# Graph convolutions on one core: every 32nd row of edges fetched by one-row transfers from SyncE and ScalarE instead of an indirect gather

## What was changed

In rounds 0 to 47 of 49 the last row of each 32 is no longer gathered by GpSimd: 48 gathers fewer in each convolution. Its 128 node rows come by 128 transfers of 1 KB each: 56 issued by SyncE, eight after each of the round's first seven sets, and 72 by ScalarE. Each engine reads the beginnings in the table, eight at a time, into registers from a list of 128 numbers that it loads for each round; `lay_out` makes the list once, by shifting the source numbers. These rows get eight places of their own behind the ring, so that ScalarE may be some rounds ahead, and the table of places that TensorE reads is mended for them by three more operations on VectorE. SyncE passes the last set of a round on only when both engines' transfers have landed. In the first convolution ScalarE's rounds stand between its copies for the sort.

```diff
+                sp.dma_start(lone_t[:, :], src_rows[0:LONE_ROUNDS * SLOTS * QT, :].rearrange("(r k) n -> r k n", k=SLOTS * QT)[:, LONE, :]).then_inc(s_lone, 16)
...
+                sp.wait_ge(s_begin, 1)
+                sp.dma_start(lone_list, lone_t[:, :]).then_inc(s_kept, 16)
...
+                dve.wait_ge(s_lone, 16)
+                v.tensor_scalar(lone_t[:, :], lone_t[:, :], ROW_BITS, None, ALU.logical_shift_left).then_inc(s_begin, 1)
...
+                me.did(v.tensor_scalar(turn_n, row_n[:, :], LONE.bit_length(), LONE_SLOTS - 1, ALU.arith_shift_right, ALU.bitwise_and))
+                me.settle()
+                me.link(v.scalar_tensor_tensor(turn_n.rearrange("a (k j) -> a k j", j=QT), fed[:, :, 1:1 + QT], float(LONE), turn_n.rearrange("a (k j) -> a k j", j=QT),
+                                               ALU.is_equal, ALU.mult))
+                me.did(v.tensor_tensor(fed[:, :, 1:1 + QT], fed[:, :, 1:1 + QT], turn_n.rearrange("a (k j) -> a k j", j=QT), ALU.add))
...
+QUADRANT = 32
+LONE = SLOTS * QT - 1
+LONE_SLOTS = 8
+LONE_ROUNDS = columns_of(E_GNN) // (SLOTS * QT)
+TOGETHER = 8
+BY_SP = TOGETHER * (SLOTS - 1)
+ROW_BITS = D.bit_length() - 1
 def issue_gathers(nc, pool, table, idx, got, s_got, s_free):
     for g in range(sets_bound(E_GNN)):
         if g >= SLOTS:
             pool.wait_ge(s_free, g - SLOTS + 1)
-        for j in range(QT):
+        for j in range(QT if g % SLOTS < SLOTS - 1 else QT - 1):
...
+def octets(eng, body):
+    assert LONE_ROUNDS % LONE_SLOTS == 0
+    for h in range(LONE_SLOTS):
+        body(h, h)
+    with eng.Fori(1, LONE_ROUNDS // LONE_SLOTS - 1) as o:
+        for h in range(LONE_SLOTS):
+            body(o * LONE_SLOTS + h, h)
+    for h in range(LONE_SLOTS):
+        body(LONE_ROUNDS - LONE_SLOTS + h, h)
+class LoneRows:
+    def __init__(self, nc, eng, engine, sem, name, listed, p0, n, lone_list, table, got):
+        self.nc, self.eng, self.engine, self.listed, self.p0, self.n = nc, eng, engine, listed, p0, n
+        self.lone_list, self.got = lone_list, got
+        self.flat = table.rearrange("(a n) d -> a (n d)", a=1)
+        self.half = (n // TOGETHER + 1) // 2
+        self.s_list, self.s_pass = sem(name + "_list"), sem(name + "_pass")
+        self.s_row = [sem(name + "_row0"), sem(name + "_row1")]
+    def load_list(self, r):
+        at = slice(self.p0, self.p0 + self.n)
+        self.eng.dma_start(self.listed[0:1, at], self.lone_list[bass.ds(r, 1), at]).then_inc(self.s_list, 16)
+    def await_list(self, r):
+        self.eng.wait_ge(self.s_list, r * 16 + 16)
+        self.eng.sem_inc(self.s_pass)
+    def fetch(self, n, h):
+        at = self.p0 + n * TOGETHER
+        nodes = self.nc.values_load_multi_w_load_instructions(
+            self.listed[0:1, at:at + TOGETHER], engines=[self.engine], min_val=0, max_val=(NP - 1) * D,
+            skip_runtime_bounds_check_because="a source is a node, the list has where its row begins, and its filling is node 0")[1]
+        for p, begin in enumerate(nodes):
+            self.eng.dma_start(self.got[at + p:at + p + 1, LONE + h, :], self.flat[:, bass.ds(begin, D)]).then_inc(
+                self.s_row[n // self.half], 16)
+    def await_rows(self, r):
+        first = 16 * TOGETHER * self.half
+        for s_row, each in zip(self.s_row, (first, 16 * self.n - first)):
+            self.eng.wait_ge(s_row, r * each + each)
+def pass_on(nc, sp, freed, lone, s_got, s_rows, s_mm, s_free, s_act):
+    def step(r, h, s, has_lone):
+        g = r * SLOTS + s
         done = None
         if past(g, 2):
             done = sp.value_load(freed[0:1, bass.ds(g - 2, 1)], min_val=1, max_val=tiles_bound(E_GNN) // QT)
-        sp.wait_ge(s_got[s], i * (16 * QT) + 16 * QT)
+        each = 16 * (QT if s < SLOTS - 1 else QT - 1)
+        sp.wait_ge(s_got[s], r * each + each)
+        if s == SLOTS - 1 and has_lone:
+            sp.sem_inc(lone.s_pass)
+            lone.await_rows(r)
+            sp.wait_ge(s_act, r + 1)
         sp.sem_inc(s_rows)
         if done is not None:
             sp.wait_ge(s_mm, done)
             sp.sem_inc(s_free)
-    rounds(sp, sets_bound(E_GNN) // SLOTS, step)
+        if has_lone:
+            if s == 0:
+                lone.await_list(r)
+            if s < SLOTS - 1:
+                lone.fetch(s, h)
+            if s == SLOTS - 2 and more(r, 1, LONE_ROUNDS):
+                lone.load_list(r + 1)
+    lone.load_list(0)
+    def one_round(r, h):
+        for s in range(SLOTS):
+            step(r, h, s, True)
+    octets(sp, one_round)
+    for s in range(SLOTS):
+        step(LONE_ROUNDS, 0, s, False)
+def lone_round(act, lone, r, h, s_free, s_act):
+    lone.await_list(r)
+    if past(r, LONE_SLOTS):
+        act.wait_ge(s_free, r * SLOTS - (LONE_SLOTS - 1) * SLOTS)
+        act.sem_inc(lone.s_pass)
+    for n in range(lone.n // TOGETHER):
+        lone.fetch(n, h)
+    if more(r, 1, LONE_ROUNDS):
+        lone.load_list(r + 1)
+    lone.await_rows(r)
+    act.sem_inc(s_act)
...
-        got = ctx.enter_context(nc.sbuf_tensor(tag + "got", [P, SLOTS * QT, D], F32))
+        got = ctx.enter_context(nc.sbuf_tensor(tag + "got", [P, LONE + LONE_SLOTS, D], F32))
...
+                lone = LoneRows(nc, act, mybir.EngineType.Activation, sem, "by_act", listed, BY_SP, P - BY_SP, lone_list, table, got)
+                lone.load_list(0)
+                octets(act, lambda r, h: lone_round(act, lone, r, h, s_free, s_act))
...
+ROWS_LEAD = 8
...
+                at_round = 0
+                def rows_before(quad):
+                    nonlocal at_round
+                    while at_round < LONE_ROUNDS and at_round * SLOTS + SLOTS - 1 <= quad + ROWS_LEAD:
+                        lone_round(act, lone, at_round, at_round % LONE_SLOTS, s_free, s_act)
+                        at_round += 1
+                rows_before(0)
...
+                    rows_before(turned_at[count])
...
+                rows_before(listed_at[0])
...
+                rows_before(quads)
```

More of the change, by code:

```diff
@@ L732, in _, with lay_out @@
                 nc.tensor.matmul(moved, corner[:, :], first[:, 1:NW + 1], start=False, stop=True).then_inc(s_moved, 1)
-def lay_out(nc, c, ps, Z, deg, dinv, rstd, table, src_rows, dst_rows, idx, lo_f, win_row, feed, freed):
+def lay_out(nc, c, ps, Z, deg, dinv, rstd, table, src_rows, dst_rows, idx, lo_f, win_row, feed, freed, lone_list):
     ntb = blocks_bound(E_GNN)
@@ L777, in lay_out @@
         row_n = step_i[0:1, :]
+        turn_n = step_f[0:1, :].bitcast(I32)
         passed = sb("passed", [P, sets])
@@ L790, in lay_out @@
         s_blank, s_src, s_passed, s_sum = (sem(x) for x in ("blank", "src", "passed", "sum"))
+        lone_t = sb("lone_t", [LONE_ROUNDS, P], I32)
+        s_lone, s_begin, s_kept = (sem(x) for x in ("lone", "begin", "kept"))
         with nc.Block() as block:
@@ L801, in _ @@
                 sp.wait_ge(s_t, 16 * GROUPS)
+                sp.wait_ge(s_kept, 16)
             @block.scalar
@@ L876, in _ @@
                     dve.wait_ge(s_rowd, q + 1)
-                    me.did(v.tensor_scalar(win_row[0:1, at], ps[0:1, 3, 0:chunk], float(NW - 1), None, ALU.min))
+                    me.did(v.tensor_scalar(win_row[:, at], ps[QUADRANT:QUADRANT + 1, 3, 0:chunk], float(NW - 1), None, ALU.min))
                     me.link(v.tensor_tensor(row_of[:, :], ps[0:1, 2, 0:chunk], step_f[0:1, at], ALU.add))
@@ L953, in issue_gathers @@
                 in_offset=bass.IndirectOffsetOnAxis(ap=idx[:, g * QT + j:g * QT + j + 1], axis=0)).then_inc(s_got[g % SLOTS], 16)
-def pass_on(nc, sp, freed, s_got, s_rows, s_mm, s_free):
-    def step(g, i, s, first, last):
+def octets(eng, body):
[36 more added lines that the diff above has]
+        g = r * SLOTS + s
         done = None
@@ L974, in row_slots @@
     slots = nc.values_load_multi_w_load_instructions(
-        feed[0:1, bass.ds(at + 1, QT)], engines=[mybir.EngineType.PE], min_val=0, max_val=SLOTS * QT - 1,
-        skip_runtime_bounds_check_because="the row's number is masked to a slot")[1]
+        feed[0:1, bass.ds(at + 1, QT)], engines=[mybir.EngineType.PE], min_val=0, max_val=LONE + LONE_SLOTS - 1,
+        skip_runtime_bounds_check_because="a slot is made of masked parts of the row's number")[1]
     return needed, slots
@@ L981, with convolve @@
 COUNTED = (SR + CT * SLOTS // 2 - 1) // (CT * SLOTS // 2) * (CT * SLOTS // 2)
-def convolve(nc, c, ps, tag, table, Z, idx, lo_f, win_row, feed, freed, count):
+def convolve(nc, c, ps, tag, table, Z, idx, lo_f, win_row, feed, freed, lone_list, count):
     quads = tiles_bound(E_GNN) // QT
@@ L1004, in convolve @@
         s_step, s_rows, s_hot, s_mm, s_add, s_free = (sem(n) for n in ("step", "rows", "hot", "mm", "add", "free"))
+        listed = ctx.enter_context(nc.sbuf_tensor(tag + "listed", [1, P], I32))
+        s_act = sem("act")
         s_got = [sem(f"got{s}") for s in range(SLOTS)]
@@ L1009, in _ @@
                 nc.scalar.copy(steps, c["iota_f"][:, :]).then_inc(s_step, 1)
```

(27 more changed lines are left out.)

## What the kernel has to compute

```python
def gcn_conv(x, W, b, src, dst, num_nodes):
    loop = jnp.arange(num_nodes, dtype=src.dtype)
    src = jnp.concatenate([src, loop])
    dst = jnp.concatenate([dst, loop])
    deg = jax.ops.segment_sum(jnp.ones_like(dst, dtype=x.dtype), dst, num_segments=num_nodes)
    dinv = jnp.where(deg > 0, jax.lax.rsqrt(deg), 0.0)
    norm = dinv[src] * dinv[dst]
    xw = x @ W
    msg = xw[src] * norm[:, None]
    out = jax.ops.segment_sum(msg, dst, num_segments=num_nodes)
    return out + b
...
h = gcn_conv(emb_weight, W1, b1, src, dst, N)
h = gcn_conv(h, W2, b2, src, dst, N)
return batch_norm(h, gamma, beta)
```

## The kernel as it stood

| | |
|---|---|
| time before | 6349.3 us, median of 3 runs (6346.29 to 6353.18) |
| profiled execution | 6347.97 us, span 6346.1 us |
| busy in the span | POOL 4331.8, PE 4242.2, DVE 3314.0, ACT 642.9 us |
| 300 to 2350 us (first convolution) | POOL 1502.58, PE 1212.68, DVE 1210.62, ACT 20.38 us |
| 2520 to 4550 us (second convolution) | POOL 1413.45, PE 1264.93, DVE 1284.29, ACT 46.34 us |

### Its profile

The page is one execution under the profiler, slowest core; times in us unless marked ns, Lnnn a source line. Parts: engine busy times, 40 slices in busy tenths (PEclk is TensorE's granted clock), DMA queues, the critical chain, the costliest instruction groups (busy, mean ns, idle before and its releaser), DMA issues. The chain is left out here.

```text
span 6346.1 us, 70139 instructions
## 1 busy us (share of the span) xinstructions
PE 4242.2 (67%) x16383; PEld 3296.1 (52%) x16384; DVE 3314.0 (52%) x6625; ACT 642.9 (10%) x1568; POOL 4331.8 (68%) x4488
## 2 busy tenths in 40 slices
PE   0255555555655676556666666666789999999926
PEld 0134444334444455444444444445578888888825
DVE  4666555666665566566666666667721222222236
ACT  2000000000000010000000000000432222222214
POOL 6577777777777725777777777775047777777753
PEclk9977777888778788787787778778679999999968
DMA  3333333333333333333333333334442222222249
GB/s 113 118 109 102 103 103 105 103 104 104 103 108 108 105 90 106 105 105 105 105 105 105 105 105 105 105 105 120 137 124 60 59 75 67 59 67 72 62 171 356
DMA packets 361486, 677.25 MB, mean 107 GB/s; under 512 B 93644, under 2 KB 230611, under 8 KB 359872
## 3 DMA queue, kind: packets, MB, share of 16 engines
q0 software_dynamic: 193216, 430.42, 23.9%
q1 hardware_dynamic: 152298, 214.48, 10.0%
q10 hardware_dynamic: 15798, 30.41, 1.3%
HBM read 543.84 MB, written 132.75 MB: 107 GB/s over the span
## 5 line engine op out<-in xcount | busy, mean ns | idle before, releaser
L951 POOL DMA_INDIRECT v_got<-rows,gnn_idx x1568 | 1481.9, 945 | 631.5 <-issue 477.2
L951 POOL DMA_INDIRECT u_got<-rows,gnn_idx x1568 | 1517.2, 968 | 477.5 <-issue 477.5
L1366 PE MATMUL ps<-u_got,u_hot 128*128 x3328 | 1150.5, 507 | 834.9 <-issue 363.4
L1084 PE MATMUL ps<-v_got,v_hot 128*128 x3328 | 1138.8, 504 | 715.0 <-SPq L963 391.3
L1366 PEld LDWEIGHTS ps<-u_got,u_hot 128*128 128x128 f32 x3328 | 803.0, 252 | 1177.1 <-issue 1035.9
L1876 POOL DMA_INDIRECT a_got<-rows,ffn_idx x1122 | 1080.7, 963 | 342.0 <-issue 342.0
L1084 PEld LDWEIGHTS ps<-v_got,v_hot 128*128 128x128 f32 x3328 | 795.4, 250 | 986.8 <-issue 849.2
L1176 DVE TENSOR_TENSOR Z<-Z,ps 128x256 f32 x1664 | 698.6, 420 | 819.0 <-PE ps L1366 635.3
L1054 DVE TENSOR_TENSOR Z<-Z,ps 128x256 f32 x1664 | 698.9, 420 | 742.9 <-PE ps L1084 559.5
L1979 PE MATMUL ps<-a_xt,a_w 128*128 128x256 f32 x3136 | 703.6, 380 | 8.1 <-DMA a_b2r<-in_L_ffn_b 8.1
L1990 PE MATMUL ps<-a_w,a_hid 128*128 128x256 f32 x3136 | 700.8, 379 | 0.0
(11 more groups left out here) (402 smaller groups left out, 2860.0 us busy)
## 6 DMA issues: line engine op xcount, KB each, us to landing
made<-a_y SPq DMA_DIRECT2D x49, 1024.0 KB, 4.6
g_y<-made SPq DMA_DIRECT2D x49, 1024.0 KB, 14.0
u_got<-rows,gnn_idx POOLq DMA_INDIRECT x1568, 2.7
v_got<-rows,gnn_idx POOLq DMA_INDIRECT x1568, 2.7
a_got<-rows,ffn_idx POOLq DMA_INDIRECT x1122
places<-a_rows ACTq DMA_DIRECT2D x11, 1224.0 KB, 5.7
rows<-Z SPq DMA_DIRECT2D x7, 1792.0 KB, 12.2
rows<-Z SPq DMA_DIRECT2D x49, 256.0 KB, 2.2
```

The lines of the kernel that those rows point to most:

```text
L951: nc.gpsimd.indirect_dma_start(out=got[:, g % SLOTS * QT + j, :], out_offset=None, in_=table, in_offset=bass.IndirectOffsetOnAxis(ap=idx[: ...
L1084: m = nc.tensor.matmul(part[:, s % 2, j, :], hot[:, s % 4, j, :], got[:, bass.ds(slots[j], 1), :], start=True, stop=True)
L1366: m = nc.tensor.matmul(part[:, k % 2, j, :], hot[:, k % 4, j, :], got[:, bass.ds(slots[j], 1), :], start=True, stop=True)
```

## Timing with the edit

The edit hardly moved the run time (+0.21%).

The changed kernel takes 6373.56 us (median of 20 runs, 6339.88 to 6381.45) against 6350.01 us (6344.35 to 6353.85, 20 runs) before: ratio 1.0021, 95% interval 1.0012 to 1.0031. It is not faster, and over all runs slower by 0.2%. POOL is busy for 4232.0 us, PE 4229.3, DVE 3308.8, ACT 642.5.

What follows compares the result with a forecast made beforehand. The prediction took GpSimd's gather issue to bound both convolutions: 120 us gone, 6 us added for the layout and some 8 us for sort copies and first lists, leaving a gain of 106 us: 6243 us, range 6215 to 6480.

Steps and rivals of the forecast that it cites:

- GpSimd's issue was the pace before: Both convolutions: they run at the pace of GpSimd's gather issue, 1.27 and 1.25 us a step.
- The ceiling of the gain: Both convolutions: 48 fewer GpSimd gathers in each save 96 x 1.25 = 120 us, if the issuing engines keep pace.
- The 6 us for the layout's additions: Layout: three long one-partition operations add an estimated 6 us.
- SyncE's 56 transfers with their seven loads: SyncE's part of a round: its 56 transfers take 22 to 27 us and fit between sets.
- The step that failed: ScalarE's round: transfers, register loads and the wait for last rows total 35 us, under GpSimd's new 38.75 us.
- 72 transfers: ScalarE's round: 72 one-row transfers at an estimated 0.40 us each take 29 us.
- 9 register loads: ScalarE's round: nine loads of eight registers at an estimated 0.4 us each take 3.6 us.
- list and last rows, at the end: End of ScalarE's round: waiting for the last rows costs 2.7 us, a figure taken from the gathers.
- the way to a slower kernel: ScalarE sets the pace: at 0.63 us a transfer its round is 52 us, the kernel about 7470 us; slower 0.35.
- this meeting and for the first lists: ScalarE's rounds meeting its sort copies, plus the first lists: some 8 us added.

## Review

### Why the prediction was wrong

**The main cause.** Taking 49 of 1,568 gathers from GpSimd in each convolution (48 were meant; the last row of the 49th round holds no edges) brought nothing because ScalarE, which issues 72 one-row transfers in each of 48 rounds, needs 40.16 us for a round of them, and that is about what GpSimd needed for a round of 32 gathers before (32 x 1.25 = 40.0 us). The pace moved from one engine to another and stayed the same. The second convolution's sums took 1959.9 us against 1957.9 before. With ScalarE reading the beginnings 24 at a time instead of 8, and nothing else altered, its round fell to 36.55 us, GpSimd's 38.75 became the pace, the second convolution took 1900.0 us and the kernel 6240.44 us (0.9819 of before); with 4 at a time the round rose by 5.12 us and the second convolution by 245.3 us, 48 times as much.

**What held.** GpSimd's issue was the pace before: between two gathers it paused only 0.30 us there, waiting for nothing, and with fewer gathers and ScalarE out of the way the time fell by what those gathers had cost. The ceiling of the gain, put at 48 x 2 x 1.25 = 120 us, was right (122.5 us for the 49 that went): both convolutions together lost 117.6 us (1991.9 to 1932.2 and 1957.9 to 1900.0). The kernel then took 6240.44 us, beside a forecast of 6243 that counted on just this. The 6 us for the layout's additions were right (the first sum starts 6.0 us later). SyncE's 56 transfers with their seven loads took 26.4 us of a round, within the 22 to 27 us forecast, and fit between the sets.

**The step that failed** was ScalarE's round, put at 35 us and so "under 38.75". By terms, from the starts in the trace of the second convolution:

| term | predicted, us | measured, us |
|---|---|---|
| 72 transfers | 29 (0.40 each) | 28.2 (0.392 each, away from the loads) |
| 9 register loads | 3.6 (0.4 each) | 9.9 (1.10 each beyond a transfer's step) |
| list and last rows, at the end | 2.7 | 2.1 |
| round | 35.3 | 40.2 |

The transfer itself was well guessed from ScalarE's large stores and SyncE's small loads. The load of eight registers was the mis-sized term: it costs ScalarE 0.865 us before the next transfer starts and another 0.235 us because that transfer is slow (0.47 instead of 0.23 us). The nine loads came 6.3 us over their term; the other two terms came 1.4 us under. The 0.4 us had been taken from a pause of 0.42 us on VectorE between two groups of additions. The trace of the kernel before has that load, of eight values too, in a row of its own, and TensorE's of four values (ns min/median/max, first and last start):

```profile
L145 DVEq TENSOR_LOAD <-gnn_win x416: 593/597/630, 279.9 to 4392.2; - x139
```

```profile
L974 PEldq TENSOR_LOAD <-feed x832: 335/1006/1248, 280.3 to 4390.1; - x167
```

VectorE's load by that pause began at 2278.61 us and took 0.595 us; VectorE's last addition ran from 2278.58 to 2279.00 us, so the pause showed only the part of the load that stuck out behind it. On ScalarE the load has nothing to hide behind. With VectorE's 0.6 us a load the same sum gives a round of 37 us, with TensorE's 1.0 us one of 41: the rows at hand lay on both sides of 38.75. That the load takes ScalarE 0.83 us and slows the transfer behind it, no row of before showed.

The prediction named ScalarE as the way to a slower kernel, and a price at which its round would be 40 us, but hung it on the transfers' price (0.47 us each), not the loads'. That the round came to 40 us after all is coincidence: the transfers took 0.39. With 3.5 us of margin in 38.75, an error of 0.7 us in something done nine times a round took it all.

The Trainium skill's page "DMA: Bandwidth & Descriptors", section "Latency and other measured facts", gives a register load (`tensor_load`) a floor of about 600 ns and says that compilers unroll to spread it. The runs here agree that part of a load is fixed (0.588 us for four values, 0.828 for eight and 1.773 for twenty-four on ScalarE), but go under the floor: 0.527 us for eight values on SyncE, and 0.268 us for one value there in the kernel before:

```profile
L961 SPq TENSOR_LOAD <-freed x780: 262/268/447, 292.4 to 4386.5; - x195
```

By the page's floor, an estimate, nine loads would be 5.4 us at least and the round 37 us, a margin under 2 us.

**The first convolution's extra.** Its sums took 15.1 us longer than before, the second convolution's 2.0. In the first ScalarE also copies halves for the sort, and each copy stands behind whole rounds of transfers. VectorE waited 127.7 us for these copies in seven places, once 45.1 us, longer than one round:

```profile
1708.11 37.14 ACTq L1020 DMA_DIRECT2D u_got<-rows  x72
1745.28 0.27 ACTq L1007 DMA_DIRECT2D u_listed<-lone_list  x1
1746.34 0.58 ACT L1527 COPY u_upper<-ps 128x512 f32<-128x512 f32 x1 [119.96 <-DMA u_got<-rows]
1746.96 0.69 DVE L1313 TENSOR_TENSOR u_X<-ps,u_upper 128x512 f32<-128x512 f32 x1 [45.06 <-ACT u_upper L1527]
```

ScalarE first works through 72 transfers, and only then makes the copy for which VectorE has waited 45 us. GpSimd, whose ring was full meanwhile, stood still for 34.8 us of it. The prediction allowed some 8 us for this meeting and for the first lists. It too goes back to ScalarE's pace: with the shorter round (24 beginnings a load) the waits fell to 13.8 us and the first convolution took 1932.2 us. With the change undone in the first convolution alone its sums took 1992.4 us again and the kernel 6343.96 us.

**What stays open.** Why the changed kernel's runs fall into two groups some 30 us apart. Two traces with the same code in the second convolution differ by 18.7 us there, of which 16 are ScalarE's round (39.82 against 40.16 us), in its ordinary steps between transfers (0.385 against 0.392 us); why those differ from one execution to another was not found. In the trace with the shorter steps the second convolution took 16.7 us less than before (1941.2 against 1957.9), so the changed kernel stands at break-even, and whether it wins or loses a little hangs on such tenths. How many of the 15.1 us of the first convolution are the one long stop, and how many its other waits, was not separated.

### What to carry to other kernels

When work goes from the engine that sets the pace to others, add up the round of each receiving engine to the tenth of a microsecond, loads of registers, list and last wait included, and compare it with the new pace, not the old one: here 38.75 us were allowed, 40.16 needed. A price that is read from an idle gap is a lower bound if the engine's own work ran over it; take it from an instruction's duration, on the engine that will run it, and look at the instruction behind it too. Batch the fixed costs of a stream first: fewer, larger register loads turned no gain into 1.8%.

### What the runs showed of the hardware

- A load of registers on ScalarE took 0.588, 0.828 and 1.773 us for 4, 8 and 24 values, about 0.35 us and 0.06 us a value; a load of 8 took SyncE 0.527 us and VectorE 0.597 us.
- The first one-row transfer behind such a load took ScalarE 0.47 us instead of 0.23, in the median, with 4, 8 and 24 values alike. The whole price of a load in a stream of transfers was thus 0.88, 1.10 and 2.06 us for 4, 8 and 24 values (mean steps in the second convolution).
- A one-row transfer of 1 KB cost 0.23 us of issue on both engines, and about 0.39 us a step with the register operations beside it, while both issued side by side. The section "Issuing engines are not separate DMA queues" of the Trainium skill's page "DMA: Bandwidth & Descriptors" says that a second issuing engine saves only the sequencer's time to start a transfer. That was the whole point here, and it was the sequencer's time that ran out: 28.2 us of transfers and 9.9 us of loads in ScalarE's round of 40.16 us.
